# A layer-norm, linear-attention and feed-forward kernel: tile 1 and weight block 0 in one load, a new opening, and no block construct

## The edit

- `first`, a new input, holds for each of 128 partitions 2 KB of token tile 1 and 2 KB of weight block 0 side by side. One load brings both, in place of two. The buffers `res` and `rows` become one buffer `front`, in which the two lie side by side; group 0 keeps its tiles in the order 0, 3, 2, 1. Weight block 0 is read from there by ScalarE and GpSimd.
- The loads are issued as: tile 0, tile 1 with block 0, block 1, tile 2, tile 3, block 2, block 3, the vectors, the rest (before: tile 0, tile 1, blocks 0 and 1, tile 2, block 2, tile 3, vectors, block 3, the rest).
- Tile 1 is normalised, transposed and rounded in two pieces of two channel blocks; VectorE rounds the first, ScalarE the second. The low part of block 0 is made in two halves.
- Epsilon goes into the sums as a third entry (count 0, mean 0, sum of squares C * eps) of the aggregate, so the addition after it goes.
- The memset that releases the dummy matmuls writes one column in place of 512, and the matmuls read it broadcast. The three dummy matmuls between and behind the first transposes become one.
- Low by high of job 0 moves directly behind its high by high; transposes of tiles 2 and 3 also wait for the copies of tiles 0 and 1 into `xn`; ScalarE rounds block 2 after these copies, not before.
- The five programs are issued with no block construct around them.

```diff
-        res = sb("res", [P, TILES, G])
-        rows = sb("rows", [P, 2, G])
+        front = sb("front", [P, TILES + 2, G])
+        res, rows = front[:, 0:TILES], front[:, TILES:TILES + 2]
+        tile1_w0 = front[:, TILES - 1:TILES + 1]
+        w0_raw = tile1_w0[:, 1].rearrange("p (c o) -> p c o", o=P)
...
-        stats = sb("stats", [P, TILES, 6])
+        stats = sb("stats", [P, TILES, 9])
...
+        def home(g, t):
+            return res[:, (0, 3, 2, 1)[t] if g == 0 else t]
...
-            return psum[:, FIRST + t].rearrange("p (c k) -> p c k", k=P)
+            start = (FIRST + t) * G + (HALF if t == 1 else 0)
+            return psum[:].rearrange("p b g -> p (b g)")[:, start:start + G].rearrange("p (c k) -> p c k", k=P)
+        PIECES = [(0, 0, CB), (1, 0, CB // 2), (1, CB // 2, CB), (2, 0, CB), (3, 0, CB)]
+        FIRST_PIECES = 3
...
-        block = ctx.enter_context(nc.Block())
-
-        @block.sync
-        def _(sp):
+        def sync_program(sp):
...
             load_tile(0, 0)
-            load_tile(0, 1)
-            load_weights(0)
+            sp.dma_start(tile1_w0, first).then_inc(tok_loaded[1], 16)
             load_weights(1)
             load_tile(0, 2)
+            load_tile(0, 3)
             load_weights(2)
-            load_tile(0, 3)
+            load_weights(3)
             sp.dma_start(vecs[:], vectors).then_inc(vec_loaded, 16)
-            load_weights(3)
...
+            def w0_low_by_halves():
+                pool.wait_ge(w_hi_ready, 1)
+                for c, done in ((0, w0_lo_first), (CB // 2, w_lo_pool)):
+                    half = slice(c, c + CB // 2)
+                    minus_hi(w_lo[:, 0, half], w0_raw[:, half], w_hi[:, 0, half]).then_inc(done, 1)
...
+            pool.memset(stats[:, :, 6:8], 0.0)
+            pool.memset(stats[:, :, 8:9], C * LN_EPS)
...
-            pool.wait_ge(tile_norm, 2)
-            w_low(0)
+            pool.wait_ge(tile_norm, FIRST_PIECES)
+            w0_low_by_halves()
             w_low(1)
...
             def tile_high(t):
-                act.wait_ge(tile_T, t + 1)
-                round_hi(tile_of(s_pair(0)[0], t), x_T(t)).then_inc(xs_hi_done, 1)
+                act.wait_ge(tile_T, t + 1 if t == 0 else t + 2)
+                c = CB // 2 if t == 1 else 0
+                round_hi(tile_of(s_pair(0)[0], t)[:, c:], x_T(t)[:, c:]).then_inc(xs_hi_done, 1)
...
             w_high(1)
-            w_high(2)
             tile_copy(0)
             tile_copy(1)
+            w_high(2)
             w_high(3)
...
-            def tile_epsilon(t):
-                dve.wait_ge(tile_mean, t + 1)
-                dve.tensor_scalar(rstd_col[:, t:t + 1], rstd_col[:, t:t + 1], LN_EPS, None, ALU.add).then_inc(tile_var, 1)
-
-            def tile_normalise(t):
+            def normalise_piece(n):
+                t, first, end = PIECES[n]
+                x = home(0, t)[:, first * P:end * P]
                 dve.wait_ge(tile_rstd, t + 1)
-                dve.tensor_scalar(res[:, t], res[:, t], mean_rstd[:, t:t + 1], mean_rstd[:, TILES + t:TILES + t + 1],
+                dve.tensor_scalar(x, x, mean_rstd[:, t:t + 1], mean_rstd[:, TILES + t:TILES + t + 1],
                                   ALU.subtract, ALU.mult).then_inc(tile_norm, 1)
+            def tile1_high_first():
+                dve.wait_ge(tile_T, 2)
+                dve.tensor_copy(tile_of(s_pair(0)[0], 1)[:, 0:CB // 2], x_T(1)[:, 0:CB // 2]).then_inc(tile1_hi_first, 1)
...
-            dve.memset(ka_hi[:, 0].bitcast(F32), 1.0).then_inc(ramp_ready, 1)
+            dve.memset(ka_hi[:, 0, 0:1].bitcast(F32), 1.0).then_inc(ramp_ready, 1)
...
-            tile_normalise(0)
-            tile_normalise(1)
+            for n in range(FIRST_PIECES):
+                normalise_piece(n)
+            tile1_high_first()
             tile_low(0)
             tile_low(1)
             tile_moments(2)
             tile_moments(3)
-            tile_normalise(2)
+            normalise_piece(3)
             dve.wait_ge(vec_loaded, 16)
...
-            tile_normalise(3)
+            normalise_piece(4)
...
+            one = ka_hi[:, 0, 0:1]
             def ramp(count):
                 for _ in range(count):
-                    pe.matmul(psum[:, 0], ka_hi[:, 0, 0:P], ka_hi[:, 0], start=True, stop=True)
+                    pe.matmul(psum[:, 0], one.broadcast_to([P, P]), one.broadcast_to([P, G]), start=True, stop=True)
...
-            transpose_tile(0)
-            ramp(2)
-            transpose_tile(1)
+            for n in range(FIRST_PIECES):
+                transpose_piece(n)
             ramp(1)
-            pe.wait_ge(xs_hi_done, 2)
             high_by_high(0, first_half)
+            low_by_high(0, first_half)
             high_by_high(1, first_half)
             pe.wait_ge(xs_lo_done, 2)
             high_by_low(0, first_half)
             high_by_low(1, first_half)
-            low_by_high(0, first_half)
             low_by_high(1, first_half)
             high_by_high(2, first_half)
             high_by_low(2, first_half)
-            transpose_tile(2)
-            transpose_tile(3)
+            pe.wait_ge(xn_done, 2)
+            transpose_piece(3)
+            transpose_piece(4)
...
+        sync_program(nc.sync)
+        scalar_program(nc.scalar)
+        gpsimd_program(nc.gpsimd)
+        vector_program(nc.vector)
+        tensor_program(nc.tensor)
```

More of the change, by code:

```diff
@@ L51, with program @@
 VEC_Q, VEC_K, VEC_V, VEC_MU_R, VEC_MU_K, VEC_PROJ = range(6)
-def program(nc, x_tok, x_t, weights, vectors, out_t):
+def program(nc, first, x_tok, x_t, weights, vectors, out_t):
     T, C = x_tok.shape
@@ L119, in program @@
         vec_loaded, vec_ready = sem("vec_loaded"), sem("vec_ready")
-        tile_mean, tile_rstd, tile_norm, tile_T = sem("tile_mean"), sem("tile_rstd"), sem("tile_norm"), sem("tile_T")
-        tile_var, ramp_ready = sem("tile_var"), sem("ramp_ready")
+        tile_rstd, tile_norm, tile_T = sem("tile_rstd"), sem("tile_norm"), sem("tile_T")
+        tile_var, ramp_ready, tile1_hi_first = sem("tile_var"), sem("ramp_ready"), sem("tile1_hi_first")
         w_loaded = [sem(f"w_loaded{n}") for n in range(len(W_BATCHES))]
-        w_hi_ready, w_lo_pool, w_lo_dve = sem("w_hi_ready"), sem("w_lo_pool"), sem("w_lo_dve")
+        w_hi_ready, w_lo_pool, w_lo_dve, w0_lo_first = sem("w_hi_ready"), sem("w_lo_pool"), sem("w_lo_dve"), sem("w0_lo_first")
         tok_loaded = [sem(f"tok_loaded{t}") for t in range(TILES)]
         xt_loaded = [sem("xt_loaded0"), sem("xt_loaded1")]
-        stats_done, mean_done, var_done = sem("stats_done"), sem("mean_done"), sem("var_done")
+        stats_done, var_done = sem("stats_done"), sem("var_done")
         rstd_done, stat_T = sem("rstd_done"), sem("stat_T")
@@ L205, in w_batch @@
             return [b for b, (first, end) in enumerate(W_BATCHES) if first <= n < end][0]
-        block = ctx.enter_context(nc.Block())
-        @block.sync
-        def _(sp):
+        def sync_program(sp):
             def load_tile(g, t):
-                sp.dma_start(res[:, t], tok_rows[g][:, t]).then_inc(tok_loaded[t], 16)
+                sp.dma_start(home(g, t), tok_rows[g][:, t]).then_inc(tok_loaded[t], 16)
             def load_tokens(g):
@@ L217, in load_tokens @@
                 elif g == 1:
-                    sp.wait_ge(tile_T, TILES)
+                    sp.wait_ge(tile_T, len(PIECES))
                 for t in range(TILES):
@@ L247, in _ @@
                     sp.wait_ge(out_stored, 16 * CB * g)
-                sp.dma_start(res[:], x_t[g]).then_inc(x_loaded, 16)
+                sp.dma_start(res, x_t[g]).then_inc(x_loaded, 16)
                 if g < LAST:
@@ L257, in _ @@
                         sp.wait_ge(xn_done, CB * (g + 1))
-                    sp.dma_start(rows[:].rearrange("p s g -> p (s g)"),
+                    sp.dma_start(rows.rearrange("p s g -> p (s g)"),
                                  stat_rows[g + 1:g + 2].rearrange("a r k -> a (r k)").broadcast_to([P, 2 * G])).then_inc(rows_loaded, 16)
@@ L271, in _, with gpsimd_program @@
             sp.wait_ge(out_stored, 16 * (CB * GROUPS + 1))
-        @block.gpsimd
-        def _(pool):
+        def gpsimd_program(pool):
             def minus_hi(lo, whole, hi):
@@ L352, in _ @@
             tile_inverse(3)
-            pool.wait_ge(tile_norm, TILES)
+            pool.wait_ge(tile_norm, len(PIECES))
             for n in range(2, 6):
@@ L433, in _, with scalar_program @@
                 add_x(g, 3)
-        @block.scalar
-        def _(act):
+        def scalar_program(act):
             def w_high(n):
                 first, end = W_BATCHES[w_batch(n)]
-                if n == first:
+                if n == 0:
+                    act.wait_ge(tok_loaded[1], 16)
+                elif n == first:
                     act.wait_ge(w_loaded[w_batch(n)], 16)
-                act.activation(w_hi[:, n], w_raw[:, n], ACT.Copy).then_inc(w_hi_ready, 1)
```

(66 more changed lines are left out.)

## The program it belongs to

```
xn  = layernorm(x)                                  # over 512 channels, eps 1e-5
q,k,v = split(xn @ Wqkv.T + bqkv); q,k = elu(scale*q)+1, elu(scale*k)+1
y   = q * cumsum(k*v) / max(sum_head(q * cumsum(k)), 1e-3)    # cumsum over tokens
attn = y @ Wproj.T + bproj
xp  = xn shifted by one token
r   = sigmoid((mu_r*xn + (1-mu_r)*xp) @ W_r.T);  kf = (mu_k*xn + (1-mu_k)*xp) @ W_k.T
out = x + attn + r * (relu(kf)**2 @ W_v.T)          # all float32
```

## The kernel as it stood

| | before |
|---|---|
| time, median of 3 | 320.88 us |
| lowest, highest | 320.47, 342.02 us |
| span of the profiled execution (slowest core; all cores) | 318.7 us (317.8 to 318.7) |
| mean granted TensorE clock of the cores | 0.999 to 1.000 |
| PE busy | 313.9 us, 99% of the span |
| DVE, POOL, ACT busy | 199.7, 197.6, 171.1 us |
| share of PE in the chain of work that ended last | 98% |
| HBM traffic | 24.67 MB on the queue, 24.9% of 16 engines' span |

### Its profile

One profiled execution on the slowest core, in us unless ns is written; L12 is line 12 of the kernel. 1 busy time (PEld: TensorE's weight loads), 2 busy tenths in 40 slices (PEclk: granted clock), 3 DMA queues, 4 the chain that ended last, 5 costly groups with the idle time before them and its releaser, 6 DMA issues.

```text
span 318.7 us, 3985 instructions; the slowest of 8 cores (317.8 to 318.7 us)
## 1 busy us (share of the span) xinstructions
PE 313.9 (99%) x1427; PEld 261.4 (82%) x1427; DVE 199.7 (63%) x295; ACT 171.1 (54%) x279; POOL 197.6 (62%) x180
## 2 busy tenths in 40 slices
PE   8999999999999999999999999999999999999996
PEld 6898888888888888888888888888888888888885
DVE  4749987999455947795215785687423574775022
ACT  2699988665524697428114479544602459832100
POOL 3759999999943497356921189654870338747310
PEclk9999999999999999999999999999999999999999
DMA  6999131500115060400024042050025000000002
GB/s 182 310 293 344 61 97 39 176 24 0 66 70 130 2 194 4 119 15 0 35 99 132 2 127 71 0 134 1 1 88 169 8 1 2 0 0 0 2 33 99
DMA packets 11475, 24.92 MB, mean 78 GB/s; under 512 B 1216, under 2 KB 1472, under 8 KB 10944
## 3 DMA queue, kind: packets, MB, share of 16 engines
q1 hardware_dynamic: 11456, 24.67, 24.9%
HBM read 20.46 MB, written 4.21 MB: 77 GB/s over the span
## 4 chain that ended last, share of the span: by engine, by line
PE 98%; DVE 0%; ACT 0%; issue 0%
PE psum L964 30%; PE psum L963 30%; PE psum L965 30%; PE psum L985 4%; PE psum L970 2%; PE psum L979 1%; PE psum L1052 0%; PE psum L1051 0%; PE psum L1050 0%; ACT pair_hi L444 0%; DVE ka_hi L809 0%; DVE res L932 0%
## 5 line engine op out<-in xcount | busy, mean ns | idle before, releaser
L963 PE MATMUL psum<-pair_hi,w_hi 128*128 128x512 f32 x304 | 118.3, 389 | 0.0
L964 PE MATMUL psum<-pair_lo,w_hi 128*128 128x512 f32 x304 | 118.3, 389 | 0.0
L965 PE MATMUL psum<-pair_hi,w_lo 128*128 128x512 f32 x304 | 118.3, 389 | 0.0
L963 PEld LDWEIGHTS psum<-pair_hi,w_hi 128*128 128x128 f32 x304 | 57.1, 188 | 12.1 <-POOL pair_lo L276 0.2
L965 PEld LDWEIGHTS psum<-pair_hi,w_lo 128*128 128x128 f32 x304 | 57.1, 188 | 11.9
L964 PEld LDWEIGHTS psum<-pair_lo,w_hi 128*128 128x128 f32 x304 | 57.1, 188 | 11.7
L523 ACT ACTIVATE ex<-psum,vecs 128x512 f32<-128x512 f32 x32 | 24.8, 774 | 55.1 <-PE psum L965 55.1
L276 POOL TENSOR_TENSOR pair_lo<-pair_raw,pair_hi 128x512 fp32r<-128x512 f32 x32 | 41.3, 1313 | 7.7 <-ACT pair_hi L444 7.7
L775 DVE TENSOR_TENSOR_SCAN y_raw<-ones,carry,psum 128x512 f32<-128x512 f32 x32 | 39.2, 1268 | 0.6
L755 DVE SCALAR_TENSOR_TENSOR pair_raw<-xn,vecs,psum 128x512 f32<-128x512 f32 x32 | 23.6, 744 | 20.0 <-ACT psum L469 9.3
L324 POOL TENSOR_TENSOR y_raw<-y_raw,qq 128x512 f32<-128x512 f32 x16 | 21.0, 1314 | 20.4 <-DVE qq L782 19.4
(11 more groups left out here) (78 smaller groups left out, 491.1 us busy)
## 6 DMA issues: line engine op xcount, KB each, us to landing
res<-x_tok SPq DMA_DIRECT2D x16, 256.0 KB, 4.6
res<-x_t SPq DMA_DIRECT2D x4, 1024.0 KB, 5.7
out_t<-res SPq DMA_DIRECT2D x15, 256.0 KB, 2.1
w_raw<-weights SPq DMA_DIRECT2D x3, 1024.0 KB, 12.8
w_raw<-weights SPq DMA_DIRECT2D x2, 1536.0 KB, 21.1
xn<-x_t SPq DMA_DIRECT2D x6, 512.0 KB, 6.2
rows<-stat_rows SPq DMA_DIRECT2D x3, 512.0 KB, 5.0
w_raw<-weights SPq DMA_DIRECT2D x4, 256.0 KB, 5.9
```

What stands on the lines that cost most here:

```text
L963: pe.matmul(to, w_hi[:, n, c], hi[:, c], start=(c == 0), stop=False)
L964: pe.matmul(to, w_hi[:, n, c], lo[:, c], start=False, stop=False)
L965: return pe.matmul(to, w_lo[:, n, c], hi[:, c], start=False, stop=(c == CB - 1))
```

## Forecast, written ahead of the run

It took TensorE as the limit from the first real matmul on; -0.8 + 0.3 - 0.2 was given as about -0.7 to -0.9 us, for a forecast of 320.0 us, range 319.1 to 321.0.

## Measured

Run time went up by 0.71%.

The kernel after is slower by a little: 322.97 us (median; 322.46 to 323.24) against 320.83 us for the kernel before (lowest 320.47; the median is 320.67 without one execution of 342.02 us), ratio 1.0071 with a 95% interval of [1.0059, 1.0082], so 2.3 us more. All ratios, and the medians and counts from the experiments on, leave out executions of 340 us and more, in which the cores of one die show a lower clock throughout. A ratio here is not the quotient of the two medians, and where the two disagree both are given.

The account below looks back on a forecast made before the run.

Parts of the forecast that it names:

- TensorE is the limit: From the first real matmul at 9.15 us on, TensorE has no idle time; time moves as real work starts earlier, less gaps.
- Tile 1, in a load twice as large: In the opening, tile 1 waits for the joint load, expected near 5.0 us, 0.4 us later than its sums began.
- its 0.8 us of gain: The -0.8 in the forecast's sum, beside +0.3 and -0.2, for the opening up to the first real matmul.
- The pieces and the missing epsilon: Tile 1 in two overlapping halves: 0.7 us, first real matmul near 8.3 us; dropping the epsilon addition: 0.15 us per tile.
- With the fast memset the dummies start and end earlier: Memset falls from 0.48 to about 0.1 us; dummies start 0.4 us earlier, ending before tile 0 is needed, path not shortened.
- A gap of 0.2 to 0.4 us behind: On TensorE behind the first real work: block 2 lands after tile 3, the vectors after block 3; costs 0.2 to 0.4 us.
- Without the block construct 0.1 to 0.3 us less: Whole kernel: issuing the programs without the block construct was expected to save 0.1 to 0.3 us.
- The way to the other side: Joint load lands at 6.8 us like block 0, tile 1's sums start 2.2 us later; 321.8 us; no separate chance given.
- Its 1.3 us for the pieces: In the case of a joint load landing at 6.8 us, the pieces give back 1.3 us in the opening.

## Afterwards

### Why the forecast of a small gain was wrong

**Main cause.** The load that brings token tile 1 and weight block 0 together made tile 1 wait for block 0. With nothing but this load taken back the new kernel took 320.36 us, ratio 0.9983 [0.9973, 0.9993] to the kernel before; with nothing but this load put into the old kernel that took 324.79 us, ratio 1.0108. The whole change measured 1.0071 and, in a second measurement, 1.0087. So the joint load costs 2.8 to 3.3 us in the new opening ((1.0071 - 0.9983) and (1.0087 - 0.9983) times 320.8 us), up to 3.7 us by the medians, and everything else together is worth a small gain, 0.5 us.

**How it costs that.** Two parts, both seen on the slowest core, where 3.11 us were lost ahead of job 4, the first job behind the opening. (The span rose by 2.9 us and the time by 2.3 us: time less span was 2.2 us in the one profiled execution before and 1.4 after, and in other executions of the old kernel 1.7 to 1.8.)

- The landing, 1.22 us net: tile 1 came 2.32 us later on this core, and the new opening won 1.10 us of it back. Before, tile 1 was a load of its own: on the slowest core of the old kernel the first two loads, tiles 0 and 1, landed 2.8 and 3.0 us after their issue. The joint load landed 5.8 us after its issue, at 7.01 us. Weight block 0, as a third load, came at 5.9 to 7.3 us in the old kernel; joined to tile 1 it came at 6.2 to 7.2. Block 0 gained nothing, and tile 1's sums started 2.0 us later in the mean of the cores. One thing seen in the traffic of the old kernel, on its slowest core, is a pause between the two (stretch, length, busy times, clock, DMA share, GB/s):

```profile
3.60:4.20 0.60, 0.60 (x3) 0.41 (x3) 0.59 (x1) 0.00 (x0) 0.00 (x0) 1.00 0.63 239
4.20:4.80 0.60, 0.60 (x3) 0.50 (x2) 0.53 (x4) 0.00 (x0) 0.00 (x0) 1.00 1.35 106
4.80:5.40 0.60, 0.60 (x3) 0.47 (x2) 0.56 (x2) 0.00 (x0) 0.54 (x1) 1.00 0.00 0
5.40:6.00 0.60, 0.60 (x3) 0.44 (x2) 0.56 (x3) 0.00 (x0) 0.23 (x2) 1.00 0.61 222
```

  The queue moves nothing from 4.8 to 5.4 us. On this core tiles 0 and 1 are complete ahead of that lull, block 0 behind it. The other seven cores moved 61 to 246 GB/s in the same stretch, so it is a full stop on one core only. On the slowest core of the new kernel the rate drops too:

```profile
4.20:4.80 0.60, 0.60 (x5) 0.52 (x4) 0.12 (x1) 0.00 (x0) 0.33 (x1) 1.00 1.03 99
4.80:5.40 0.60, 0.58 (x3) 0.17 (x1) 0.00 (x0) 0.00 (x0) 0.24 (x1) 1.00 0.23 48
5.40:6.00 0.60, 0.00 (x0) 0.00 (x0) 0.00 (x0) 0.00 (x0) 0.00 (x0) 1.00 0.88 297
```

  and the joint load is complete only behind it. What makes the lull was not tried and stays open, and so does whether it is what makes the joint load late: with the joint load taken back, one core moved nothing from 4.8 to 5.4 us either and yet had block 0 at 4.91 us. What is shown is that tile 1 waits as long as block 0, and what that costs. The Trainium skill, page "DMA: Bandwidth & Descriptors", section "Why a DMA increments its semaphore by 16 and not by 1", says that only the full count of 16 means that all data has landed and that no lower value tells which bytes have. The trace agrees in that VectorE and ScalarE, one wanting tile 1 and the other block 0, are released together at 7.01 us.

- The clock, 1.89 us. TensorE had done its 12 dummies at 5.37 us and then had no work for 3.12 us. The granted clock fell to the lower level, 1.2 GHz: 0.51 in the mean from 8.5 to 14.5 us, with 27 matmuls started in these 6 us where a core at 1.00 started 46. With 20 dummies in place of 12 the clock stayed at 1.00 on all cores of the profiled execution and the kernel, beside the new one on the same chip, went from ratio 1.0087 to 1.0048, 1.25 us less (1.9 us less by the medians), though its joint load landed as late as 7.41 us. Some executions still had a core with a lower mean clock, one of four there and four of nine in another measurement, so these figures are what 20 dummies give back and not the whole cost of the low clock. The Trainium skill, page "TensorE: Matmul & The Clock Gate", section "Part 1: The HAM clock gate (the "warmup" mystery)", describes an idle or cold state of 1.2 GHz and a busy or warm state of 2.4 GHz. The granted clock of 0.51 behind the gap, and 1.00 with more dummies, agrees.

**The forecast step by step.**

- TensorE is the limit, so the time moves by the start of real work: held, but for the clock. Behind job 4 nothing changed: 297.0 us to the end of the span before, 296.9 after.
- Tile 1, in a load twice as large, is there near 5.0 us, 0.4 us later than before: this is the step that failed. It was 6.2 to 7.2 us, 2.0 us later in the mean. The forecast took the size of the joint load for what matters; the row with block 0 awaited until 6.82 us stood beside it, and the joint load is not done before block 0 is. Even the 0.4 us are missing from the sum: its 0.8 us of gain are the pieces (0.7) and the epsilon (0.15) alone, and with 0.4 taken off the sum gives some 0.3 to 0.5 us in place of 0.7 to 0.9.
- The pieces and the missing epsilon win 0.7 us and a little: from tile 1's sums to the first real matmul it was 3.94 or 3.95 us on five cores and is 3.31 us at the high clock, so some 0.6 us were won, about as estimated. On the other three cores, the slowest among them, it was 4.43 to 4.54 us, and 1.1 to 1.2 us were won; the half microsecond on top is the next step.
- With the fast memset the dummies start and end earlier, which does not shorten the path by itself: this failed both ways. The start moved by 0.54 us, from 1.46 to 0.92. In the old kernel the dummies ended at 6.95 us on three cores, in the way of the transposes. Its slowest core, and then a core whose dummies had ended at 5.94:

```profile
5.63 0.54 DVE L704 TENSOR_SCALAR res<-res,mean_rstd 128x512 f32<-128x512 f32 x1
...
6.74 0.82 PE L979 MATMUL psum<-ident,res 128*128 128x128 f32 x4
```

```profile
5.51 0.54 DVE L704 TENSOR_SCALAR res<-res,mean_rstd 128x512 f32<-128x512 f32 x1
...
6.20 0.63 PE L979 MATMUL psum<-ident,res 128*128 128x128 f32 x4 [0.26 <-DVE res L704]
```

  The first has tile 0 normalised at 6.17 us and transposes it at 6.74, as the last dummy is coming to its end, and the second at 6.05 and 6.20. With the late joint load this gain turned into a loss: the dummies ended at 5.37 to 6.41 us, the earlier end lengthened the idle time, and the clock was not in the sum at all.
- A gap of 0.2 to 0.4 us behind, from block 2 and the vectors: with late real work it did not show (12.53 us from the first real matmul to job 4 on the core at the high clock, 12.55 before). With the joint load taken back it did, where real work started early: one core started at 7.71 us and needed 13.45 us to job 4 in place of 12.5, with TensorE waiting 0.59 us for the split of block 2.
- Without the block construct 0.1 to 0.3 us less: in the old kernel this alone gave ratio 0.9974 [0.9954, 0.9994], 0.8 us by the ratio and 0.5 us by the medians, 0.2 us of it outside the span of the profile.
- The way to the other side that the forecast named, the joint load landing as late as block 0 and 321.8 us, is what happened. It fell short of 322.97 us by about 1.2 us: it left out the clock (1.89 us on the slowest core), and the other way the block construct (0.5 to 0.8 us). Its 1.3 us for the pieces came near what the slowest core won, but with the dummies' earlier end in it.

**Where the expected gain went.** The new kernel without the joint load is at 0.9983 [0.9973, 0.9993], the old kernel without its block construct at 0.9974 [0.9954, 0.9994]; their intervals overlap. So apart from the block construct no gain of the new opening can be shown. Real work starts earlier on most cores (7.71 to 8.82 us against 8.45 to 9.26), but on the two cores that end last block 0 came at 7.6 us, and ScalarE splits it ahead of rounding the transposed tiles; their first real matmul is at 8.8 us. The slowest span moved from 318.7 to 318.5 us in the profiled executions.

### What to carry to other kernels

A load is ready when its last byte is, so join two pieces only if they are wanted at the same time; look up in the trace when the later piece landed on its own, and put that in the sum for the earlier one. When warm-up work on TensorE is made to start sooner or is thinned out, look at what stands between its end and the first real work on every core, from both sides: dummies that run too long hold real work up (by about half a microsecond on three cores here), and a gap behind them (1.45 to 3.12 us here) was followed by a stretch at the low clock that cost up to 1.9 us. Put the gain of a new opening against the core whose load lands last, not against the typical one.

### What the runs showed of the hardware that was not expected

- On the slowest core the granted clock was 0.51 in the mean for 6 us after TensorE had idled for 3.12 us behind its dummies. The length of the idle time alone does not tell whether it falls: in one execution it fell on a core with 1.45 us of idle time and stayed at 1.00 on one with 1.43, and in the old kernel with the joint load it stayed at 1.00 on a core with 2.02 us. What decides it stays open here.
- The same 512 KB load, second in the queue, landed anywhere from 5.4 to 8.5 us on different cores and executions, while the first load of 256 KB was in use at 3.4 to 4.2 us.
- The same 12 dummies, started in the same moment, took 4.45 us on one core and 5.49 us on another.
- Leaving out the block construct took 0.8 us off the time by the ratio and 0.5 us by the medians (320.80 to 320.28 us); of these 0.2 us lay outside the span and the rest in it.
